# Two chained cross-attention blocks: output rows in two parts, the opening loads as steps of the list, and a new list

## The chip, the cores and the metric

The kernel runs on 8 cores of one Trainium2 chip. Each core handles 4 of the 32 batches; weights and constants are repeated on every core, and the cores exchange nothing. The metric is device time in microseconds (us) of the slowest core, as the median of several runs. Engine names: PE is TensorE (PEld its weight loads), DVE is VectorE, ACT is ScalarE, POOL is GpSimd, SP is SyncE, which here issues DMAs only.

## What is computed

Two cross-attention layers follow each other on the rows `x` of each batch (112 rows of 320), both against the same 375 context tokens of width 512. Each has 20 heads of width 16, scores over the text tokens and over the image tokens (separate softmaxes that are added), and a projection with bias and residual:

```python
# layer 0, per batch
q, k_text, v_text = x @ Wq, text @ Wk, text @ Wv          # text: 77 tokens
ip_k, ip_v = ip @ Wk_ip, ip @ Wv_ip                       # ip: the other 298 tokens
text_out = softmax(q_h @ k_h.T * scale) @ v_h             # by head
text_probs = softmax(q @ k_text.T * scale)                # over all heads at once
sem = (text_probs @ text) @ ip.T * scale
ip_out = (softmax(q_h @ ip_k_h.T * scale + 0.5 * sem) * spatial_mask) @ ip_v_h
x = (text_out + ip_out) @ Wout + bout + x
# layer 1: the same without sem; 367 text tokens, 8 image tokens under a mask made from 4 boxes per batch
```

## The kernel before

Everything is float32; products whose operands were split into a high and a low part (`hi`, `lo`) are three matmuls instead of one. The work of a core is a list of named steps, `ORDER`, written by hand. A step reads `batch.kind.arguments`. Every engine walks the same list in order and does what the step means to it; between engines there are only semaphores. So the list fixes the order of each engine's queue and not the time. The kinds that matter here:

- `weight.w`: the two halves of weight `w` are split. ScalarE casts each loaded half to `w_hi` (L532), VectorE subtracts to `w_lo` (L718; POOL does it for weights 5 to 7, L951). The loads come by SP (L431) into 7 stages of 320 KB, which are used in turn: load `n` waits until `n - 6` halves have been subtracted. `load.n` stands for one load.
- `ctx`, `kt`, `k.lay.m`, `v.lay.u`, `q.lay`: context split, text keys, keys, values, queries. `begin` in front of a step does the first half of its matmuls. `gram`, `tp`, `tpn`, `tpT`, `sem`, `semT` make `sem`. `next` loads the context and `xT` of a batch (L421, L424).
- `qs.lay.j`, `ks.lay.j`: stacking. DMAs (L383) copy quarters of the split queries and keys into `q_st` and `k_st`. SP issues `qs` of layer 0, `qs` of layer 1 for even j, and `ks` of layer 1; POOL the others. `masked` and `extra` are two further copies by SP. `qs` waits for the queries, `ks.1` for the layer before in the same buffer.
- `max.lay.h`: scores of a head for the maximum (TensorE L1121, then VectorE L794 to L799). `mT.lay.half` transposes the maxima, ScalarE scales them, and SP copies the rows into `q_st` (L403, `MAX_ROWS_BY = ("SP", "SP")`).
- `exp.lay.g.c`, `pv.lay.g`: scores again with the maximum in them (L1137), exponentials (ScalarE L603, L609; VectorE adds `sem`, L811), attention times values (L1160).
- `oT.lay.n` (three steps): the outputs are transposed back, and VectorE divides by the sums (`normalise`, L823 to L842). Text and image parts are in `hs` and `hs2`; at n = 2 the two are added, first 256 columns, then the other 64, and `hs_done` is raised.
- `hsT.lay`: TensorE transposes `hs` in three blocks of 128 columns, ScalarE copies them to `rowT` (L549). `out.lay`: three products with `wo` add up in one bank, and VectorE adds the residual (L855). Layer 0 then goes through `xT.1` and `q.1` into layer 1.
- `fill`: matmuls without use, beside the last batch. `warm`: five at the very start.

Steps named in `Ring.BACK` take three PSUM banks in turn, the others another three; a step claims its bank when the one before it in that bank has been read. SP's first issues are not in the list but stand ahead of it, as a fixed series: context, loads 0 to 3, constants, loads 4 and 5, `xT`, `Wq[0]`, loads 6 to 11. In layer 1 of batch b and layer 0 of batch b + 1 the list interleaves two batches.

## Time and profile before

| what | value |
|---|---|
| median of 3 runs (lowest, highest) | 302.35 us (302.13, 303.14) |
| the profiled execution: time, span of its slowest core | 301.1 us, 299.3 us |
| spans of the 8 cores | 294.3 to 299.3 us |
| busy share of the span: PE, PEld, DVE, ACT, POOL | 93%, 81%, 62%, 46%, 20% |
| chain that ended last, by engine | PE 72%, DVE 9%, DMA 5%, SP's queue 5%, ACT 5%, issue 2% |

How to read it: the rows further down are from the slowest core of that execution, in us from the start of its span. The span is shorter than the execution's time by what lies before its first and behind its last instruction, 1.8 us. Busy shares are averages over stages that differ; a wait counts only on the engine that sets the end at that place.

### The profile page before, as it was taken

What the parts mean: (1) busy time and instruction counts of PE and PEld (TensorE: products, weight loads), DVE (VectorE), ACT (ScalarE), POOL (GpSimd) and SP (SyncE); (2) the same over time, 40 slices, a digit from 0 to 9 for tenths busy, and PEclk for the clock granted to TensorE, in tenths of its full rate; (3) what the DMA queues carried; (4) which work ended last, traced back from release to release, by engine and by line L of the source; (5) the groups of instructions that cost most, each with busy time, mean ns of one, the idle gap of its engine ahead of it and who ended that gap; (6) DMA issues with size and microseconds to landing.
All of it is one profiled execution on the core that took longest, in us unless ns stands there. A gap on an engine that the chain in (4) does not pass through costs nothing.

```text
span 299.3 us, 7260 instructions; the slowest of 8 cores (294.3 to 299.3 us)
## 1 busy us (share of the span) xinstructions
...
## 2 busy tenths in 40 slices
...
GB/s 168 290 261 150 226 176 104 47 2 254 160 121 210 82 20 36 114 201 55 46 189 140 60 93 29 135 36 78 132 180 79 29 2 53 123 157 4 5 2 41
DMA packets 22052, 32.10 MB, mean 107 GB/s; under 512 B 5596, under 2 KB 17338, under 8 KB 22011
## 3 DMA queue, kind: packets, MB, share of 16 engines
...
q8 instruction: 23, 0.38, 0.5%
...
## 4 chain that ended last, share of the span: by engine, by line
PE 72%; DVE 9%; DMA 5%; SPq 5%; ACT 5%; issue 2%; POOL 1%; DVEq 0%; POOLq 0%
PE ring_banks L1007 42%; PE outputs_pair L1160 8%; PE ring_banks L1121 6%; PE ring_banks L1137 6%; PE ring_banks L1017 4%; DVE row_max L794 3%; SPq L383 3%; ACT prob L603 3%; DMA ctx_in<-in_ctxT_dram 2%; DMA xT_in<-in_xT_dram 2%; DVE prob L811 2%; PE ring_banks L1268 2%; PE outputs_pair L1121 1%; DMA k_st<-k_lo 1%; POOL w_lo L951 1%
## 5 line engine op out<-in xcount | busy, mean ns | idle before, releaser
L1007 PE MATMUL ring_banks<-w_hi,ctx_hi 128*125 128x320 f32 (+1 forms) x128 | 42.4, 331 | 5.0 <-issue 5.0
L1137 PE MATMUL ring_banks<-q_st,k_st 103*125 103x224 f32 x240 | 42.3, 291 | 2.0 <-DMA q_st<-max_rows 0.9
L1121 PE MATMUL ring_banks<-k_st,q_st 96*112 96x376 f32 (+1 forms) x130 | 38.1, 357 | 3.8 <-DMA q_st<-q_lo 1.8
L811 DVE TENSOR_TENSOR prob<-ring_banks,semT 125x448 f32<-125x448 f32 x60 | 34.2, 618 | 9.9 <-PE ring_banks L1137 8.5
L1007 PE MATMUL ring_banks<-w_lo,ctx_hi 128*125 128x320 f32 (+1 forms) x128 | 40.3, 315 | 0.0
L1007 PE MATMUL ring_banks<-w_hi,ctx_lo 128*125 128x320 f32 (+1 forms) x128 | 40.1, 313 | 0.0
L1137 PEld LDWEIGHTS ring_banks<-q_st,k_st 103*125 103x125 f32 x240 | 33.3, 188 | 7.8 <-issue 3.5
L1160 PE MATMUL outputs_pair<-prob,val 125*17 125x112 f32 x1280 | 37.3, 260 | 2.2 <-ACT prob L603 1.9
L603 ACT ACTIVATE prob<-prob 125x448 f32<-125x448 f32 x60 | 32.8, 577 | 12.2 <-DVE prob L811 12.2
L799 DVE CUSTOM_DVE_ANT_0 ring_banks<-ring_banks,sem_f 112x298 f32<-112x298 f32 x80 | 37.3, 466 | 0.0
L1160 PEld LDWEIGHTS outputs_pair<-prob,val 125*17 125x17 f32 x1280 | 28.5, 97 | 8.3 <-ACT prob L603 3.9
L383 POOL DMA_DIRECT2D q_st<-q_hi x16 | 8.8, 555 | 125.4 <-ACT q_hi L523 124.5
L609 ACT ACTIVATE prob<-ring_banks 125x448 f32<-125x448 f32 x60 | 29.5, 545 | 5.9 <-PE ring_banks L1137 5.5
L794 DVE TENSOR_REDUCE row_max<-ring_banks 112x2 f32<-112x734 f32 x25 | 22.9, 918 | 10.9 <-PE ring_banks L1121 10.7
L1007 PEld LDWEIGHTS ring_banks<-w_hi,ctx_hi 128*125 128x125 f32 (+1 forms) x128 | 23.8, 186 | 7.2 <-issue 6.1
L1121 PEld LDWEIGHTS ring_banks<-k_st,q_st 96*112 96x112 f32 (+1 forms) x130 | 20.7, 177 | 9.3 <-issue 4.3
L1007 PE MATMUL ring_banks<-ctx_hi,w_hi 128*128 128x298 f32 (+2 forms) x80 | 27.0, 337 | 0.0
L1007 PE MATMUL ring_banks<-ctx_lo,w_hi 128*128 128x298 f32 (+2 forms) x80 | 25.9, 323 | 0.0
L1007 PE MATMUL ring_banks<-ctx_hi,w_lo 128*128 128x298 f32 (+2 forms) x80 | 25.9, 323 | 0.0
L798 DVE TENSOR_REDUCE row_max<-ring_banks 112x1 f32<-112x77 f32 x80 | 18.6, 233 | 10.6 <-PE ring_banks L1121 10.4
L1007 PEld LDWEIGHTS ring_banks<-w_lo,ctx_hi 128*125 128x125 f32 (+1 forms) x128 | 23.9, 187 | 0.1
L1007 PEld LDWEIGHTS ring_banks<-w_hi,ctx_lo 128*125 128x125 f32 (+1 forms) x128 | 23.7, 185 | 0.1
...
## 6 DMA issues: line engine op xcount, KB each, us to landing
...
wq<-in_Wq_dram SPq DMA_DIRECT2D x2, 576.0 KB, 8.3
```

What stands on the lines that cost most here:

```text
L383: queue.dma_start(words(st)[32 * third:32 * third + 32, j:PAIRS:QUADS, :], part[32 * quad:32 * quad + 32, 0:n, :])\
L603: nc.scalar.activation(dst, dst, ACT.Exp).then_inc(prob_done, 1)
L609: nc.scalar.activation(dst, bank(b, "exp", 1, g, c)[0:CT, 0:GROUP_W], ACT.Exp).then_inc(free(b, "exp", 1, g, c), 1)
L794: nc.vector.tensor_reduce(row_max[:, text:text + 2], t[0:S, :, IP1:T], AX_X, ALU.max)
L798: nc.vector.tensor_reduce(row_max[:, text:text + 1], t[0:S, IP0:T], AX_X, ALU.max)
L799: nc.vector.tensor_tensor_reduce(t[0:S, 0:IP0], t[0:S, 0:IP0], sem_f[:, 0:IP0], 1.0, LEAST, ALU.add, ALU.max, row_max[:, image:image + 1]) ...
L811: nc.vector.tensor_tensor(prob[0:CT, n % 2, c * GROUP_W:(c + 1) * GROUP_W].rearrange("p (h s) -> p h s", h=4), bank(b, "exp", 0, g, c)[0:C ...
L1007: last = nc.tensor.matmul(dst, *terms[t], start=(t == 0), stop=(t == n - 1))
L1017: last = nc.tensor.transpose(dst, src, identf[0:n, 0:n])
L1121: last = nc.tensor.matmul(t[0:S, 0:TP], q_st[place][0:rows, p, r * S:r * S + S], k_st[place][0:rows, p, :], start=True, stop=True)
L1137: last = nc.tensor.matmul(t[0:CT, r * PAIR_W:r * PAIR_W + PAIR_W], k_st[place][0:K_EXP, p, c * CT:c * CT + CT], q_st[place][0:K_EXP, p, :] ...
L1160: last = nc.tensor.matmul(pv[n % 2][32 * j:32 * j + PV_W, a * S:a * S + S], val[0:CT, place_of(b, lay), u, h * PV_W:h * PV_W + PV_W], prob ...
```

## The change

The step `hsT.lay` becomes `hsT.lay.0` (columns 0 to 255 of `hs`, two transposes) and `hsT.lay.1` (the rest, one transpose), each with a bank and a copy to `rowT` of its own. `normalise` adds the first 256 columns after n = 1 and the other 64 after n = 2, each with its count of `hs_done`. `out` gets a first half, `begin.out`, which claims the bank and does two of the three products; `out` does the third. SP's fixed series shrinks to the first context load; all other early loads, the constants, `xT` and `Wq[0]` become steps (`load.n`, `consts`, `x`, `wq.0`) with places in the list. The whole list is laid out anew, with the same matmuls otherwise. The lines of the list stand shortened here:

```diff
--- before.py
+++ after.py
@@ -49 +49 @@
 ORDER = """
-0.ctx.0.0 0.ctx.0.1 0.qs.0.0 0.weight.0 0.ctx.0.2 0.warm.0 0.ks.0.0 0.weight.1 0.kt.0 0.weight.2 0.k.0.0 0.k.0.1 0.weight.3
-0.k.0.2 0.weight.4 0.q.0 0.v.0.0 0.gram.0 0.v.0.1 0.tp.0 0.tpn.0 0.begin.v.0.2 0.tpT.0 0.v.0.2 0.sem.0 0.semT.0 0.max.0.0
-0.load.15 0.max.0.1 0.max.0.8 0.ks.0.1 0.max.0.9 0.max.0.2 0.ks.0.2 0.max.0.3 0.weight.5 0.max.0.10 0.begin.k.1.0 0.qs.0.1
-0.max.0.11 0.max.0.4 0.load.13 0.begin.v.0.3 0.max.0.5 0.ones.0 0.qs.0.2 0.qs.0.3 0.v.0.3 0.load.12 0.max.0.6 0.load.14
...
-1.max.0.11 0.exp.1.1.2 1.max.0.4 0.pv.1.0 0.exp.1.2.0 1.max.0.5 1.max.0.6 0.exp.1.2.1 1.max.0.7 1.semT.0 0.exp.1.2.2
-1.qs.0.3 1.max.0.16 0.pv.1.1 1.max.0.17 0.exp.1.3.0 1.max.0.18 0.exp.1.3.1 0.exp.1.3.2 1.max.0.19 0.pv.1.2 1.mT.0.0 1.ks.1.0
-1.max.0.12 1.masked 0.exp.1.4.0 0.exp.1.4.1 1.max.0.13 0.exp.1.4.2 1.max.0.14 1.max.0.15 0.pv.1.3 0.pv.1.4 1.mT.0.1 0.oT.1.0
-1.exp.0.0.0 0.oT.1.1 1.exp.0.0.1 1.ks.1.1 1.exp.0.0.2 1.v.1.0 1.exp.0.1.0 1.exp.0.1.1 1.exp.0.1.2 0.oT.1.2 1.begin.v.1.1
...
-1.oT.0.2 2.q.0 1.kip 2.next 1.hsT.0 1.v.1.2 2.qs.0.0 2.qs.0.1 2.ctx.0.0 2.ctx.0.1 1.out.0 2.ctx.0.2 2.kt.0 1.xT.1 2.k.0.0
...
-1.exp.1.2.0 2.max.0.7 2.max.0.16 1.exp.1.2.1 1.exp.1.2.2 2.max.0.17 1.pv.1.1 2.mT.0.0 1.exp.1.3.0 1.exp.1.3.1 2.max.0.18
-2.max.0.19 1.exp.1.3.2 2.max.0.12 1.pv.1.2 2.max.0.13 2.kip 1.exp.1.4.0 1.exp.1.4.1 1.exp.1.4.2 2.max.0.14 2.max.0.15
...
-3.oT.1.2 2.out.1 3.hsT.1 2.store.1 3.store.1 3.out.1 2.fill.7.324
+0.ctx.0.0 0.load.1 0.ctx.0.1 0.weight.0 0.ctx.0.2 0.warm.0 0.consts 0.load.2 0.weight.1 0.kt.0 0.weight.2 0.load.0 0.k.0.0
+0.load.4 0.k.0.1 0.weight.3 0.k.0.2 0.weight.4 0.gram.0 0.q.0 0.load.3 0.load.8 0.v.0.0 0.v.0.1 0.tp.0 0.ks.0.0 0.tpn.0
+0.begin.v.0.2 0.ks.0.1 0.load.5 0.ks.0.2 0.tpT.0 0.v.0.2 0.load.7 0.load.6 0.sem.0 0.x 0.max.0.0 0.wq.0 0.load.9 0.qs.0.0
+0.max.0.1 0.max.0.8 0.semT.0 0.max.0.9 0.max.0.2 0.load.10 0.load.11 0.weight.5 0.qs.0.1 0.load.14 0.begin.k.1.0 0.max.0.3
+0.qs.0.2 0.max.0.10 0.max.0.11 0.begin.v.0.3 0.qs.0.3 0.load.15 0.max.0.4 0.load.12 0.max.0.5 0.v.0.3 0.ones.0 0.max.0.6
+0.max.0.7 0.load.13 0.max.0.16 0.k.1.0 0.mT.0.0 0.ks.0.3 0.weight.6 0.max.0.17 0.max.0.18 0.begin.k.1.1 0.max.0.19
...
+0.exp.1.2.2 1.qs.0.3 1.max.0.7 0.exp.1.3.0 1.max.0.16 0.pv.1.1 2.next 0.pv.1.2 1.mT.0.0 0.exp.1.3.1 1.max.0.17 1.ks.1.0
+1.max.0.18 0.exp.1.3.2 1.max.0.19 0.exp.1.4.0 0.exp.1.4.1 1.max.0.12 1.semT.0 1.max.0.13 0.exp.1.4.2 0.pv.1.3 1.max.0.14
+1.max.0.15 1.ks.1.1 0.pv.1.4 1.exp.0.0.0 1.mT.0.1 1.exp.0.0.1 1.exp.0.0.2 0.oT.1.0 1.exp.0.1.0 0.oT.1.1 2.qs.0.0 1.exp.0.1.1
+1.exp.0.1.2 1.v.1.0 0.oT.1.2 1.ks.1.2 1.exp.0.2.0 0.hsT.1.0 1.exp.0.2.1 1.ks.1.3 1.masked 1.pv.0.0 1.pv.0.1 1.begin.v.1.1
...
+2.max.0.7 2.ks.0.3 2.max.0.16 1.exp.1.3.0 1.exp.1.3.1 2.semT.0 2.max.0.17 2.max.0.18 1.exp.1.3.2 1.pv.1.2 2.mT.0.0 2.ks.1.0
+2.masked 2.max.0.19 2.ks.1.1 1.exp.1.4.0 2.max.0.12 1.exp.1.4.1 2.max.0.13 1.exp.1.4.2 2.max.0.14 2.ks.1.2 1.pv.1.3 2.kip
...
+3.exp.1.4.2 2.hsT.1.1 3.pv.1.3 3.pv.1.4 3.oT.1.0 3.oT.1.1 3.oT.1.2 2.begin.out.1 2.out.1 3.hsT.1.0 3.hsT.1.1 2.store.1
+3.store.1 3.begin.out.1 3.out.1 2.fill.7.324
@@ -111 +114 @@
 
     BACK = ("max", "mT", "oT", "hsT", "out", "xT")
     NO_BANK = ("begin", "pv", "store", "residual", "tpn", "ctx", "weight", "warm", "ip", "ones", "masks", "wo", "wq", "load",
-               "next", "qs", "ks", "masked", "extra", "kip")
+               "next", "x", "consts", "qs", "ks", "masked", "extra", "kip")
 
 
     PAIRED = ("max", 1)
@@ -122 +125 @@
         read = [(n, 1) for n in range(2 * each + 1)]
         self.slot, self.nth, self.before = {}, {}, {}
         for b, step in steps:
-            if step[0] in self.NO_BANK:
+            if step[:2] == ("begin", "out"):
+                step = step[1:]
+            if step[0] in self.NO_BANK or (b,) + step in self.slot:
                 continue
             width = 1
             if step[:2] == self.PAIRED:
@@ -409 +414 @@
                 stack(queue, k_st[place_of(b, lay)], k_stacked[lay], words(k_hi), j, quad, third)
             stack(queue, k_st[place_of(b, lay)], k_stacked[lay], words(k_lo), j, quad, 2)
 
+        def chunks_of(step):
+
+            return ((0, KC - 1), (KC - 1, KC))[step[2]] if step[0] == "hsT" else (0, KC)
+
         def all_periods(step_of_engine):
             for b, step in steps:
                 step_of_engine(b, step)
@@ -432 +441 @@
 
 
             load(0)
-            for n in range(0, 4):
-                load_weight(n)
-            sp.dma_start(consts[:, :], c_const).then_inc(const_loaded, 16)
-            for n in range(4, 6):
-                load_weight(n)
-            load_x(0)
-            sp.dma_start(wq[:, 0], Wq[0]).then_inc(wq_loaded[0], 16)
-            for n in range(6, len(LOADS) - 4):
-                load_weight(n)
 
             def scores_read(b):
 
@@ -491 +491 @@
                     for lay in range(2):
                         sp.dma_start(wo[:, lay], Wo[lay]).then_inc(wo_loaded[lay], 16)
                 elif kind == "wq":
-                    sp.dma_start(wq[:, 1], Wq[1]).then_inc(wq_loaded[1], 16)
+                    sp.dma_start(wq[:, step[1]], Wq[step[1]]).then_inc(wq_loaded[step[1]], 16)
+                elif kind == "consts":
+                    sp.dma_start(consts[:, :], c_const).then_inc(const_loaded, 16)
+                elif kind == "x":
+                    load_x(0)
                 elif kind == "load" and step[1] < len(LOADS):
                     load_weight(step[1])
                 elif kind == "next":
@@ -545 +549 @@
                 copy(text_k[:, :], bank(b, "kt", 0)[0:TP - IP0, 0:C]).then_inc(free(b, "kt", 0), 1)
 
             def rows_transposed(b, *step):
+                first, end = chunks_of(step)
                 act.wait_ge(*filled(b, *step))
-                copy(rowT[:, :, :], bank(b, *step)[:, 0:KC * S].rearrange("p (k s) -> p k s", k=KC)).then_inc(free(b, *step), 1)
+                copy(rowT[:, first:end, :], bank(b, *step)[:, first * S:end * S].rearrange("p (k s) -> p k s", k=end - first))\
+                    .then_inc(free(b, *step), 1)
 
             def keys(b, lay, m):
                 if m == 0 and b + lay > 0:
@@ -835 +841 @@
                     else:
                         last = nc.vector.tensor_tensor(dst, num[:, :, 0:DH], den, ALU.mult)
                 last.then_inc(free(b, *step), 1)
-                if n == 2:
+                if n > 0:
 
                     dve.wait_ge(*freed(b, *step))
-                    for part, dst in zip(hs2, (hs[:, 0:MOST * DH], hs[:, MOST * DH:C])):
-                        last = nc.vector.tensor_tensor(dst, dst, part, ALU.add)
-                    last.then_inc(hs_done, 1)
+                    dst = (hs[:, 0:MOST * DH], hs[:, MOST * DH:C])[n - 1]
+                    nc.vector.tensor_tensor(dst, dst, hs2[n - 1], ALU.add).then_inc(hs_done, 1)
 
             def last_outputs(g):
                 n = GROUPS * turn_of[B - 1, 1] + g
@@ -1172 +1177 @@
                 transposed(b, ("oT", lay, n), lambda t: [(t[0:S, e * P:e * P + P], att[:, g, a, :])
                                                          for e, (g, a) in enumerate(pieces)])
 
-            def output(b, lay):
-                evacuated(b, "hsT", lay)
-                if b == 0:
-                    pe.wait_ge(wo_loaded[lay], 16)
-                t = claim(b, "out", lay)
-                product(t[0:S, 0:C], [(rowT[:, k, :], wo[:, lay, k, :]) for k in range(KC)]).then_inc(full(b, "out", lay), 1)
+            def output(b, lay, half):
+                evacuated(b, "hsT", lay, half)
+                if half == 0:
+                    if b == 0:
+                        pe.wait_ge(wo_loaded[lay], 16)
+                    claim(b, "out", lay)
+                t = bank(b, "out", lay)
+                for k in range(*chunks_of(("hsT", lay, half))):
+                    last = nc.tensor.matmul(t[0:S, 0:C], rowT[:, k, :], wo[:, lay, k, :], start=(k == 0), stop=(k == KC - 1))
+                if half == 1:
+                    last.then_inc(full(b, "out", lay), 1)
 
             def rows_transposed(b, step, src):
-                transposed(b, step, lambda t: [(t[:, k * S:k * S + S], src[:, k * P:k * P + P]) for k in range(KC)])
+                first, end = chunks_of(step)
+                transposed(b, step, lambda t: [(t[:, k * S:k * S + S], src[:, k * P:k * P + P]) for k in range(first, end)])
 
             def image_tokens(b, step, name):
 
@@ -1232 +1243 @@
                 elif kind == "oT":
                     outputs_transposed(b, *step[1:])
                 elif kind == "hsT":
-                    pe.wait_ge(hs_done, turn_of[b, step[1]] + 1)
+                    pe.wait_ge(hs_done, 2 * turn_of[b, step[1]] + 1 + step[2])
                     rows_transposed(b, step, hs)
                 elif kind == "out":
-                    output(b, step[1])
+                    output(b, step[1], half)
                 elif kind == "tp":
                     text_scores(b)
                 elif kind == "tpT":
```


In the new list SP's steps come in this order up to the first row maxima: `load.1 consts load.2 load.0 load.4 load.3 load.8 load.5 load.7 load.6 x wq.0 load.9 qs.0.0 load.10 load.11 qs.0.1 load.14 qs.0.2 qs.0.3 load.15 load.12 load.13 mT.0.0`; around batch 1's layer 0: `2.next 1.mT.0.0 1.ks.1.0 1.ks.1.1 1.mT.0.1 2.qs.0.0 1.ks.1.2 1.ks.1.3 1.masked 1.extra 2.qs.0.1 1.qs.1.0`. Before, the latter read `1.mT.0.0 1.ks.1.0 1.masked 1.mT.0.1 1.ks.1.1 1.ks.1.2 1.ks.1.3 2.next 2.qs.0.0 2.qs.0.1 1.qs.1.0 1.extra`.

TensorE's steps from `mT.0.0` to the first scores, before and after: batch 1, `max.12`, two of `exp`, `max.13`, `exp`, `max.14`, `max.15`, two `pv`, `mT.0.1`, `oT.1.0` become five `exp`, seven `max`, `semT`, two `pv`; batch 2, six `exp`, six `max`, three `pv` become three `exp`, five `max`, two `pv`, `oT.1.0`. In every one of the eight places `begin.out` stands behind the second `hsT`.

## Rows read from the trace of the kernel before

**Rows 1.** Stretches: busy us (instructions) by engine, granted clock, DMA share, GB/s.
```profile
core 3: us, PE busy (x) PEld busy (x) DVE busy (x) ACT busy (x) POOL busy (x), PEclk, DMA share, GB/s
0.00:45.00 45.00, 33.20 (x173) 28.19 (x174) 23.50 (x79) 16.48 (x31) 18.59 (x28) 0.92 0.88 211
38.00:40.00 2.00, 1.49 (x7) 1.52 (x8) 1.06 (x5) 0.00 (x0) 1.86 (x3) 0.81 1.02 285
40.00:45.00 5.00, 4.73 (x22) 4.14 (x21) 3.08 (x23) 0.53 (x1) 1.29 (x3) 0.73 0.47 121
45.00:299.30 254.30, 244.04 (x2671) 215.31 (x2669) 162.94 (x495) 121.30 (x280) 42.54 (x81) 1.00 0.36 89
```

**Rows 2.** TensorE's timeline, opening: start, length, instruction, count, idle before and releaser.
```profile
12.47 0.52 PE L1007 MATMUL ring_banks<-w_hi,ctx_hi 128*78 128x320 f32 x1 [3.48 <-issue]
...
21.22 2.20 PE L1007 MATMUL ring_banks<-xT_in,wq 128*128 128x112 f32 x18
...
28.39 0.38 PE L1007 MATMUL ring_banks<-w_hi,ctx_hi 128*125 128x320 f32 x1 [1.54 <-issue]
...
38.51 0.73 PE L1121 MATMUL ring_banks<-k_st,q_st 96*112 96x376 f32 x3 [1.76 <-DMA q_st<-q_lo]
...
44.44 0.77 PE L1121 MATMUL ring_banks<-k_st,q_st 96*112 96x376 f32 x3 [0.27 <-DMA k_st<-k_lo]
```

**Rows 3.** TensorE's timeline, body.
```profile
113.97 0.27 PE L1017 MATMUL ring_banks<-consts,row_max 112*32 112x112 f32 x1
...
118.86 0.48 PE L1137 MATMUL ring_banks<-q_st,k_st 103*125 103x224 f32 x2 [0.93 <-DMA q_st<-max_rows]
...
135.24 2.26 PE L1007 MATMUL ring_banks<-xT_in,wq 128*128 128x112 f32 x18 [0.92 <-DMA xT_in<-in_xT_dram]
...
175.86 0.27 PE L1017 MATMUL ring_banks<-consts,row_max 112*32 112x112 f32 x1
...
181.23 0.48 PE L1137 MATMUL ring_banks<-q_st,k_st 103*125 103x224 f32 x2
...
256.02 0.51 PE L1017 MATMUL ring_banks<-consts,hs 112*128 112x112 f32 x3 [0.68 <-DVE hs L842]
```

**Rows 4.** SP's queue on the timeline: issue start and length.
```profile
6.35 0.78 SPq L441 DMA_DIRECT2D wq<-in_Wq_dram  x1
...
129.51 0.44 SPq L424 DMA_DIRECT2D xT_in<-in_xT_dram  x1
...
142.34 0.59 SPq L383 DMA_DIRECT2D q_st<-q_lo  x1
148.14 1.22 SPq L383 DMA_DIRECT2D q_st<-q_hi  x2
```

**Rows 5.** DMA issues, 0 to 60 us: KB each, median us to landing.
```profile
wq<-in_Wq_dram SPq DMA_DIRECT2D x1, 576.0 KB, 11.0
...
k_st<-val POOLq DMA_DIRECT2D x2, 102.8 KB, 10.8
...
x_mid<-in_x_dram ACTq DMA_DIRECT2D x1, 140.0 KB, 2.3
```

**Rows 6.** ScalarE's timeline, opening: casts of weight halves.
```profile
8.40 0.72 ACT L532 CAST w_hi<-prob 128x640 fp32r<-128x640 f32 x1 [0.36 <-DMA prob<-in_w_k_text_dram]
...
11.68 0.72 ACT L532 CAST w_hi<-prob 128x640 fp32r<-128x640 f32 x1 [0.22 <-DMA prob<-in_w_k_ip_dram]
...
24.86 0.73 ACT L532 CAST w_hi<-prob 128x640 fp32r<-128x640 f32 x1 [1.58 <-DMA prob<-in_w_v_text_dram]
```

**Rows 7.** VectorE's timeline, opening.
```profile
10.82 1.55 DVE L718 TENSOR_TENSOR w_lo<-prob,w_hi 128x640 fp32r<-128x640 f32 x2
...
27.79 0.50 DVE L777 SCALAR_TENSOR_TENSOR q_all_lo<-ring_banks,q_all_hi 128x336 fp32r<-128x336 f32 x1
```

**Rows 8.** All engines' timeline, the end.
```profile
293.18 0.22 DVE L842 TENSOR_TENSOR hs<-hs,tp 112x64 f32<-112x64 f32 x1
...
293.99 0.44 ACT L549 COPY rowT<-ring_banks 128x336 f32<-128x336 f32 x1 [4.33 <-PE ring_banks L1017]
...
294.49 1.87 PE L1007 MATMUL ring_banks<-wo,rowT 128*112 128x320 f32 x6 [0.53 <-ACT rowT L549]
```

73 lines of the change are left out of this document (37 added, 36 removed).

## The prediction, made before the changed kernel had run

> **What bounds the kernel now.** I read the stretches first. From 45 us to the end TensorE (PE) is busy 244.0 of 254.3 us at full clock; before 45 it is busy 33.2 of 45 [rows 1]. So 11.8 us of idle time lie in the opening and some 10 in all the rest, and a change that leaves the matmuls alone can win or lose only there. Next I read TensorE's timeline for the single waits. In the opening it waits 3.48 us ahead of the first weight product at 12.47, 1.54 ahead of 28.39, and 1.76 ahead of 38.51 [rows 2]; in the body no wait is much over 1 us [rows 3]. Last I read SP's queue, the landings and the other engines for what sets the opening. SP issued all early loads without a pause, Wq[0] at 6.35 [rows 4]. Wq[0] then needed 11.0 us to land, where 140 KB alone landed in 2.3 [rows 5]: the queue was full and the DMA engines set the pace. ScalarE waits for the weight halves: load 0 reaches it at 8.40, load 3 at 11.68, load 9 only at 24.86 [rows 6].
>
> **The change, part by part.** The sum is made against the profiled execution (301.1 us, of it 299.3 span). The median of the runs shown is 302.35, so 1.25 us are added at the end.
>
> *Maximum rows all by SP.* The diff does not touch MAX_ROWS_BY, which names SP twice before too. Worth nothing.
>
> *Opening, first weight.* Loads 0 to 3 reach ScalarE 3.28 us apart over three steps, 1.09 us per half of 320 KB [rows 6]. Load 0 is now behind loads 1 and 2 and the 67.5 KB of constants: 8.40 + 2 x 1.09 + 0.23 = 10.81. Two casts (0.72 each) and VectorE's second subtraction (1.55 for two [rows 7]) end near 13.1, against 12.37 now. TensorE starts kt about 0.7 us late (bounds 0 and 1.1, by how much VectorE, held until 10.82 by the context, still hides).
>
> *Opening, SP's queue.* The fixed series of issues becomes steps of the list, and load 8 stands seventh, behind loads 1, 2, 0, 4, 3 and the constants. It waits until both halves of weight 0 are subtracted, since stage 1 is reused. So SP stands still from about 4 to 13.2 us, and loads 5, 7, 6, x, Wq[0] and 9 stand behind it. Everything issued earlier has arrived by 10.81 + 2 x 1.09 = 13.0. An isolated transfer needs 2.3 us for 140 KB, of which 0.48 is data at the rate above, so 1.8 us pass before data, and the loads run dry until 15.0. Then come four halves (4.4 us), x (0.6), Wq[0] (2.0) and load 9 (1.1): Wq[0] at 21.9, load 9 at 23.0. That is the fast rate. The slow bound: from Wq[0] at 17.35 (6.35 + 11.0) to load 9 at 24.86 four halves took 1.88 us each. By it Wq[0] lands at 26.9 and load 9 at 28.8. I take 23.5 and 25.0, nearer the fast rate, since two copies by POOL shared the slow stretch [rows 5], and these now fall partly into the dry one.
>
> What wants them: q.0 began at 21.22 [rows 2]. It is late by 0.7 and now has gram ahead of it (12 matmuls, about 1.7), so it comes at 23.6, and Wq[0] at 23.5 is just in time. In return the 1.54 us wait goes: there v.0.1 had the bank of q.0, which VectorE gave back at 28.29 [rows 7], and with gram moved ahead it gets gram's bank. Text scores then follow q.0 by 2.0 us and two value units of 1.8, at 29.2; load 9 at 25.0 lets ScalarE (cast, gram, three query copies) and VectorE (1.5) through just by then. Now they come at 28.39 + 1.8 = 30.2. So 1.0 us would be won there. But heads 6 and 7 wait at 44.44 for a key stacking by POOL [rows 2], which stands behind weight 5, whose loads 10 and 11 are now issued only behind the first query stacking, near 30. I take the opening as +0.3 us; bounds -1.0 (all of it passes on) and, at the slow rate (q.0 3.3 us late, less the 1.0), +2.3.
>
> That the engines are shared shows in POOL's own copies of 103 KB, which needed 10.8 us in the full queue [rows 5]. The Trainium skill (DMA: Bandwidth & Descriptors, "Queues, rings and completion order") says that each engine goes round-robin by packets between the queue rows that have work. By it these copies, about 0.7 us at the rate above, would drain wholly while SP's row is dry, and the opening would come to -0.4 instead of +0.3; no row shows a dry stretch here.
>
> *SP's order in the body.* The loads of batch 2 (2.next) stand behind all of batch 1's key stackings now: x is issued at 129.51 [rows 4], and 2.q.0 waits 0.92 us for it at 135.24 [rows 3]. In the new list 2.next precedes 1.mT.0.0: -0.9 (bounds -0.9 and 0). In exchange 2.qs.0.0 stands ahead of 1.ks.1.2, 1.ks.1.3, 1.masked and 1.extra: eight issues of 0.61 us, 4.9 in all, come after it. SP has that time: it is done with 2.qs.0.1 at 142.9 and stands until 148.14 [rows 4]. Nothing, then (bound +1, where ScalarE's 2.k.0.0 waits for 1.ks.1.3 and holds the queries behind it).
>
> *From maxima to scores.* From 1.mT.0.0 (113.97) to the landing of its row maxima (118.86) 4.9 us pass, and TensorE's list fills 4.0 of them: the wait of 0.93 [rows 3]. The new list has two score steps, three heads and semT more in between, and one oT and one mT less: the wait goes, -0.9 (bounds -0.9 and 0). In batch 2 it is the other way round: 5.37 us lie between (175.86 to 181.23 [rows 3]), and the new list has three score steps (1.0), a head (0.25) and an attention step (0.9) less and one oT (0.5) more, about 3.7 of the 4.9 needed: a new wait of 1.2. VectorE's maxima slow these heads anyway, so I take +0.6 (bounds 0 and 1.2).
>
> *Rows in two parts.* The adding of 256 columns moves ahead of the last third's three instructions, and VectorE waits for itself once more. The last 64 columns then need one transpose and a copy of 112 elements instead of 336 (0.44 us [rows 8]). In the list begin.out always stands behind the second hsT, so the first two products do not run ahead of the second part of the rows; only its copy is hidden. Where other work covers this chain today nothing changes; the eight extra copies and waits fall on ScalarE and VectorE, busy 121 and 163 of the 254 us [rows 1], beside TensorE. If that cover fails, each costs some 0.3 us. At batch 3, layer 0, TensorE waits 0.68 us at 256.02 [rows 3] and then for the copy: -0.5 (bounds -0.9 and 0). At the end the product starts at 294.49, 1.1 us after the last add ended [rows 8]: its copy is partly ahead, -0.25 (bounds -0.5 and +0.2, the added wait).
>
> Sum: 0.3 - 0.9 - 0.9 + 0.6 - 0.5 - 0.25 = -1.65 us. 301.1 becomes 299.45, the median 302.35 becomes 300.7.
>
> **The rivals.**
> *A, slower: SP's stand at load 8.* The loads behind it land at the slow rate. It decides once Wq[0] lands after 23.6. At 26.9 q.0 waits 3.3 us and the opening costs +2.3. And the clock can fall behind such a wait: around and after the 1.76 us wait the granted clock was 0.81 in 38 to 40 and 0.73 in 40 to 45 us, between the levels of 1.2 and 2.4 GHz [rows 1, 2], which is 0.19 x 2 + 0.27 x 5 = 1.7 us lost. So +2.3 to +4.0, with the rest -1.95: 302.7 to 304.4, say 303.6. For it: the engines were full until 24 us. Against it: what shared them comes elsewhere. The Trainium skill (TensorE: Matmul & The Clock Gate, "What's actually happening") has the throttled clock as the default and activity as what lifts it; by that rule the fall would follow, and the trace agrees.
>
> *B, no change: the waits come back elsewhere.* Each wait won is under 1 us and a new list makes its own: 2.exp.0.0.0 takes its full 1.2, 2.qs.0.0 costs 0.5, the split only 0.25. Then 0.3 - 1.8 + 1.2 + 0.5 - 0.25 = -0.05: about 302.3. For it: only one of its waits is covered by a measured slack.
>
> *C, faster than I say.* The opening's 1.0 us passes on: -1.0 in place of +0.3, 299.4. Against it speaks the stacking behind weight 5.
>
> **How the numbers follow.** A change within 0.3% (0.9 us) is about what a measurement of this kernel can't tell from none. My forecast 0.44 (299.6 to 301.8 by itself), A 0.21, B 0.21, C 0.14. Faster: 0.42 of the forecast and C, 0.56; same: the forecast's other 0.02 and 0.18 of B, 0.20; slower: A and the 0.03 left of B, 0.24. The range reaches down to C's end and up to A's middle: 299.0 to 303.6.
>
> **What would show it.** Right: SP's issue of load 8 near 13 us and of x near 15; the first weight product near 13.2; Wq[0] landing by 24; no wait ahead of v.0.1; none for x at 2.q.0 nor for the row maxima at 1.exp.0.0.0, and one under 1.2 us at 2.exp.0.0.0; the last product about 0.25 us closer to the last add. Wrong: a wait of over 1 us for Wq[0], or a granted clock under full between 24 and 35 us; heads 6 and 7 of batch 0 later than 45; ScalarE standing at 2.k.0.0 long enough to hold TensorE; waits of over 1 us at new places of the body.

## The result, and the profile after

The changed kernel takes 314.7 us (median of five runs, 313.45 to 315.7) beside 302.4 of the kernel before: a ratio of 1.039, 95% interval 1.034 to 1.044. I had forecast 300.7, within 299.0 to 303.6. In what follows ratios are to the kernel before on the same chip; a few disturbed runs are left out of them, so that a median need not be the ratio times 303.

The stretches of the profiled execution (312.8 us of span, core 6):

```profile
core 6: us, PE busy (x) PEld busy (x) DVE busy (x) ACT busy (x) POOL busy (x), PEclk, DMA share, GB/s
0.00:45.00 45.00, 30.25 (x150) 26.03 (x151) 19.63 (x54) 15.88 (x30) 15.99 (x25) 0.86 0.72 182
10.00:20.00 10.00, 5.85 (x27) 5.73 (x28) 5.07 (x7) 3.65 (x6) 5.52 (x7) 0.66 0.42 126
44.00:50.00 6.00, 6.00 (x23) 5.97 (x24) 3.22 (x17) 0.00 (x0) 3.19 (x5) 0.55 0.66 163
45.00:312.80 267.80, 253.91 (x2694) 224.59 (x2692) 167.41 (x520) 122.18 (x289) 44.78 (x85) 0.98 0.35 89
165.00:170.00 5.00, 4.98 (x26) 4.82 (x25) 3.11 (x10) 0.83 (x3) 4.94 (x11) 0.66 0.90 222
```

The kernel before, from 10 to 20 us (core 3):

```profile
10.00:20.00 10.00, 7.53 (x44) 7.38 (x45) 6.80 (x10) 4.57 (x9) 5.79 (x8) 0.83 1.00 266
```

Until 45 us TensorE ran 150 matmuls where it ran 173 [rows 1], and between 10 and 20 us the DMA engines, full in the kernel before, were busy 0.42. Behind 45 us the granted clock is no longer full throughout. TensorE's opening and body, beside [rows 2, 3]:

```profile
14.15 0.53 PE L1012 MATMUL ring_banks<-w_hi,ctx_hi 128*78 128x320 f32 x1 [5.21 <-issue]
...
24.65 0.44 PE L1012 MATMUL ring_banks<-ctx_hi,w_hi 128*128 128x376 f32 x1 [3.01 <-DVE w_lo L724]
...
30.07 2.16 PE L1012 MATMUL ring_banks<-xT_in,wq 128*128 128x112 f32 x18
...
43.85 0.63 PE L1126 MATMUL ring_banks<-k_st,q_st 96*112 96x376 f32 x1 [2.08 <-DMA q_st<-q_lo]
...
53.05 1.28 PE L1126 MATMUL ring_banks<-k_st,q_st 96*112 96x376 f32 x3 [2.67 <-DMA k_st<-k_lo]
...
66.42 0.45 PE L1142 MATMUL ring_banks<-q_st,k_st 103*125 103x224 f32 x2
...
128.56 0.48 PE L1142 MATMUL ring_banks<-q_st,k_st 103*125 103x224 f32 x2
...
144.90 2.16 PE L1012 MATMUL ring_banks<-xT_in,wq 128*128 128x112 f32 x18
...
163.66 0.57 PE L1126 MATMUL ring_banks<-k_st,q_st 101*112 101x376 f32 x2 [1.32 <-issue]
...
203.68 0.48 PE L1142 MATMUL ring_banks<-q_st,k_st 103*125 103x224 f32 x2 [0.32 <-DMA q_st<-max_rows]
```

The first score step of the kernel before was:

```profile
56.98 0.46 PE L1137 MATMUL ring_banks<-q_st,k_st 103*125 103x224 f32 x2
```

The first query product starts at 30.07 (it was 21.22), heads 6 and 7 wait until 53.05 (44.44), and the first score step comes at 66.42, 9.4 us later than in the kernel before; by the median of the eight cores it is 8.9 us (64.4 against 55.5). From there to the end 246.4 us pass on this core, 242.3 before. So some 9 us of the loss are there by the first score step and 4 come after it. The waits for x and for the first row maxima of batch 1 (128.56, 144.90) are gone, as forecast; a new one stands at 163.66.

SP's queue, beside [rows 4]: the last issue ahead of the stand, load 8, x and Wq[0].

```profile
4.14 0.61 SPq L440 DMA_DIRECT2D prob<-in_w_k_ip_dram  x1
14.08 0.33 SPq L440 DMA_DIRECT2D prob<-in_w_v_text_dram  x1
...
16.10 1.95 SPq L433 DMA_DIRECT2D xT_in<-in_xT_dram  x1
18.09 0.59 SPq L494 DMA_DIRECT2D wq<-in_Wq_dram  x1
```

ScalarE, beside [rows 6]: the casts of load 5 and load 9, and one of batch 2's keys in the body.

```profile
23.01 0.72 ACT L536 CAST w_hi<-wo 128x640 fp32r<-128x640 f32 x1 [4.32 <-DMA wo<-in_w_k_text_dram]
...
29.84 0.73 ACT L536 CAST w_hi<-prob 128x640 fp32r<-128x640 f32 x1 [0.29 <-DMA prob<-in_w_v_text_dram]
...
157.00 0.47 ACT L564 CAST k_hi<-ring_banks 128x376 fp32r<-128x376 f32 x1 [3.65 <-DMA k_st<-k_lo]
```

Load 5, on which the keys of TensorE's list depend, comes only at 23; I had it at 17.2. The end, beside [rows 8]:

```profile
306.94 0.22 DVE L848 TENSOR_TENSOR hs<-hs,tp 112x64 f32<-112x64 f32 x1
...
307.53 0.50 ACT L554 COPY rowT<-ring_banks 128x224 f32<-128x224 f32 x2 [4.42 <-PE ring_banks L1022]
...
307.98 1.84 PE L1188 MATMUL ring_banks<-wo,rowT 128*112 128x320 f32 x6 [0.39 <-ACT rowT L554]
```

From the last add's end (307.16) to the product 0.82 us pass, where it was 1.09.

### The profile page after: what moved, and what is told of

Same layout as the page of the kernel before. It is cut to its first block, busy times and chain, and to the rows that moved or that the text cites. A ratio compares the mean times of both kernels' runs of the same rounds, so it can differ in the third digit from the quotient of the medians.

```text
span 312.8 us, 7276 instructions; the slowest of 8 cores (307.1 to 312.8 us)
## 1 busy us (share of the span) xinstructions
PE 284.2 (91%) x2842; PEld 250.6 (80%) x2842; DVE 187.0 (60%) x573; ACT 138.1 (44%) x319; POOL 60.8 (19%) x109
## 4 chain that ended last, share of the span: by engine, by line
PE 70%; DMA 9%; ACT 6%; DVE 6%; SPq 3%; issue 2%; POOL 2%; ACTq 0%; DVEq 0%; POOLq 0%
PE ring_banks L1012 34%; PE outputs_pair L1165 8%; PE ring_banks L1126 7%; PE ring_banks L1142 7%; PE ring_banks L1022 5%; PE ring_banks L1188 4%; ACT prob L609 3%; DMA wo<-in_w_k_text_dram 3%; DMA prob<-in_w_k_text_dram 3%; POOL w_lo L956 2%; DMA k_st<-k_lo 2%; PE outputs_pair L1126 2%; DVE row_max L800 2%; DVE prob L817 2%; DMA prob<-in_w_v_text_dram 1%
## 5 line engine op out<-in xcount | busy, mean ns | idle before, releaser
L1126 PE MATMUL ring_banks<-k_st,q_st 96*112 96x376 f32 (+1 forms) x130 | 40.4, 375 | 9.3 <-issue 3.1
L1142 PEld LDWEIGHTS ring_banks<-q_st,k_st 103*125 103x125 f32 x240 | 34.0, 188 | 6.1 <-issue 2.0
L1126 PEld LDWEIGHTS ring_banks<-k_st,q_st 96*112 96x112 f32 (+1 forms) x130 | 21.7, 187 | 16.3 <-issue 9.6
L1012 PE MATMUL ring_banks<-ctx_hi,w_hi 128*128 128x298 f32 (+2 forms) x80 | 28.1, 351 | 3.0 <-DVE w_lo L724 3.0
L1012 PE MATMUL ring_banks<-ctx_lo,w_hi 128*128 128x298 f32 (+2 forms) x80 | 27.0, 337 | 0.0
L1012 PE MATMUL ring_banks<-ctx_hi,w_lo 128*128 128x298 f32 (+2 forms) x80 | 26.9, 337 | 0.0
```

The source lines that it names most:

```text
L1012: last = nc.tensor.matmul(dst, *terms[t], start=(t == 0), stop=(t == n - 1))
L1126: last = nc.tensor.matmul(t[0:S, 0:TP], q_st[place][0:rows, p, r * S:r * S + S], k_st[place][0:rows, p, :], start=True, stop=True)
L1142: last = nc.tensor.matmul(t[0:CT, r * PAIR_W:r * PAIR_W + PAIR_W], k_st[place][0:K_EXP, p, c * CT:c * CT + CT], q_st[place][0:K_EXP, p, :] ...
```

## The experiments

Eighteen kernels ran. Most edits move names in the list; unchanged names between are left out.

### First: stand, loads, list, split

e1_no_stand, in the changed kernel's list:

```diff
-0.load.8
 0.load.5
-0.load.7
 0.load.6
 0.x
 0.wq.0
+0.load.7
+0.load.8
 0.load.9
```

> The changed kernel with loads 7 and 8 (the two that wait for a stage) moved behind Wq[0] in the list; load 0 stays behind load 2 and the constants, loads 10 and 11 stay behind the first query stacking. Theory (SP's stand at load 8 makes the opening): Wq[0] lands by 19, the first query product starts near 24 instead of 29, the first score step near 58 to 60, and the time is 304 to 307. Rival 1 (load 0 late and loads 10, 11 late, whose weight 5 holds the last key stacking of POOL): the first score step stays near 64 and the time is 311 to 314. Rival 2 (the list and the row split in the body cost it): 312 or more.

Measured 1.0201 (1.0128 to 1.0274), some 6 us over the kernel before: between the theory and its rivals. Wq[0] was issued at 7.74 instead of 18.09 and the first query product started at 24.21, but what follows it stayed late (TensorE's timeline of this run):

```profile
24.21 2.16 PE L1012 MATMUL ring_banks<-xT_in,wq 128*128 128x112 f32 x18
...
39.16 0.62 PE L1126 MATMUL ring_banks<-k_st,q_st 96*112 96x376 f32 x1 [3.58 <-DMA q_st<-q_lo]
...
47.73 1.28 PE L1126 MATMUL ring_banks<-k_st,q_st 96*112 96x376 f32 x3 [2.27 <-DMA k_st<-k_lo]
```

e2_old_loads, at the head of the changed kernel's list, with these names taken out where they stood:

```diff
+0.load.0 0.load.1 0.load.2 0.load.3 0.consts 0.load.4 0.load.5 0.x 0.wq.0
+0.load.6 0.load.7 0.load.8 0.load.9 0.load.10 0.load.11
```

> The changed kernel with SP's opening issues in the order of the kernel before (loads 0 to 3, constants, loads 4, 5, x, Wq[0], loads 6 to 11, then the rest of the list). Theory: all of the opening's 9 us come back, and the last stretch's 1.7 us stay: 303 to 305. Rival 1: the same, 303 to 305 (it parts from the theory in the run before). Rival 2 (body and split): 310 or more. What I forecast of the body alone (-1.9) would give 300 to 301.

Measured 1.0101 (1.0070 to 1.0132). With SP's opening undone 3 us are left, a little over the theory's 303 to 305 and far from the 300 to 301 that I gave the body. TensorE's one large wait is for heads 6 and 7:

```profile
44.54 0.97 PE L1126 MATMUL ring_banks<-k_st,q_st 96*112 96x376 f32 x2 [5.28 <-DMA k_st<-k_lo]
```

e3_before_new_loads, in the kernel before:

```diff
-            for n in range(0, 4):
-                load_weight(n)
+            load_weight(1)
             sp.dma_start(consts[:, :], c_const).then_inc(const_loaded, 16)
-            for n in range(4, 6):
+            for n in (2, 0, 4, 3, 8, 5, 7, 6):
                 load_weight(n)
             load_x(0)
...
-            for n in range(6, len(LOADS) - 4):
+            for n in range(9, len(LOADS) - 4):
                 load_weight(n)
```

> The kernel before with SP's fixed series in the changed kernel's order (load 1, constants, loads 2, 0, 4, 3, 8, 5, 7, 6, x, Wq[0], 9), but loads 10 and 11 still straight behind load 9, and nothing else changed. Theory: SP stands at load 8 until 13 to 14 us, Wq[0] lands after 26, the time is 309 to 312. Rival 1 without its late loads 10 and 11: 303 to 305. Rival 2: 302 to 303.

Measured 1.0133 (1.0082 to 1.0185), some 4 us: between the theory and its rivals, so the stand alone can't be the 9 us.

e4_split_alone, the kernel before with the changed functions, and so for every batch and layer:

```diff
-0.hsT.0
+0.hsT.0.0 0.hsT.0.1
...
-0.out.0
+0.begin.out.0 0.out.0
```

> The kernel before with the output rows in two parts (both parts and the claim of the bank in the place of the one step before) and nothing else changed. Theory: what I forecast for the split, -0.75, is within reach but most of it needs the new places in the list: 301.5 to 302.8. Rival 2 (the added copies and waits cost 1 to 2 us at the places without cover): 303 to 305.

Measured 1.0026 (0.9992 to 1.0061): no change that can be told, and a gain of at most 0.1%; so most of the 0.75 us that I forecast for the split is not there in the places of the old list.

### Second: heads 6 and 7, and POOL's copies

e5_keys_first, POOL's steps in the changed kernel's list:

```diff
 0.ks.0.2
+0.ks.0.3
 0.weight.5
-0.ks.0.3
 0.weight.6
```

> The changed kernel with the last key stacking of layer 0, batch 0 (0.ks.0.3, heads 6 and 7) moved on POOL ahead of weight 5's subtraction; SP's loads as in the changed kernel. Theory now (two waits of the same size: SP's stand, then heads 6 and 7, whose stacking stands behind weight 5 and lands at 53 us behind three loads): TensorE's 2.67 us wait at heads 6 and 7 goes and the half clock after it, 3.5 to 4.5 us less than the changed kernel, ratio to the kernel before 1.023 to 1.028. Rival (all of the cost is the stand; the second wait is only its echo and comes back at weight 5's keys): 0 to 1 us less, ratio 1.035 to 1.039.

Measured 1.0350 (1.0281 to 1.0420): the rival's number, but not its reason. The wait did go: the first score step came at 61.3 (median of the cores) against 64.4. Most of it was given back in batch 2, where TensorE now waited 1.3 to 2.4 us by core for row maxima that had cost the changed kernel 0.1 to 0.7, and the clock fell on all eight cores behind 150 us, on four in the changed kernel (TensorE on core 1 of this run):

```profile
198.44 0.48 PE L1142 MATMUL ring_banks<-q_st,k_st 103*125 103x224 f32 x2 [2.01 <-DMA q_st<-max_rows]
```

e6_copies_late, POOL in the changed kernel:

```diff
-            pool.wait_ge(aux_loaded, 16)
-            for lay in range(2):
-                pool.dma_start(words(k_st[lay])[AUX:K_EXP, :, :], aux_in[:, lay:lay + 1, :].to_broadcast([NMASK + 2, PAIRS, TP]))\
-                    .then_inc(aux_stacked, 16)
...
                     stack_k(nc.gpsimd, b, 0, step[2])
+                    if b == 0 and step[2] == 2:
+                        pool.wait_ge(aux_loaded, 16)
+                        for lay in range(2):
+                            pool.dma_start(words(k_st[lay])[AUX:K_EXP, :, :], aux_in[:, lay:lay + 1, :].to_broadcast([NMASK + 2, PAIRS, TP]))\
+                                .then_inc(aux_stacked, 16)
```

> The changed kernel with POOL's two copies of 103 KB (k_st from val) issued behind 0.ks.0.2 (near 36 us) instead of at 14.6 us. Theory (they share the engines and slow SP's packets between 20 and 25 us): load 5 lands at 21 to 22 instead of 23.0, Wq[0] at 26 to 27 instead of 29.1, and the time is 1.5 to 3 us less, ratio 1.029 to 1.034. Rival (SP's own restart and the rate of the weights set it, the copies do not matter): Wq[0] within 0.7 us of 29.1, ratio 1.036 to 1.042.

Measured 1.0492 (1.0427 to 1.0556), slower than theory and rival both said. On the slowest core load 5 was cast at 22.93, no sooner than in the changed kernel; but the cores differ. From load 8's issue to load 5's landing there passed, in us:

| core | 0 | 1 | 2 | 3 | 4 | 5 | 6 | 7 | median |
|---|---|---|---|---|---|---|---|---|---|
| changed kernel | 7.9 | 8.5 | 8.2 | 10.0 | 7.6 | 7.1 | 8.9 | 9.8 | 8.3 |
| e6_copies_late | 5.1 | 9.2 | 7.2 | 4.2 | 8.3 | 5.1 | 4.7 | 5.6 | 5.3 |

In the five other kernels with both the stand and the copies in the opening (e3, e5, e11, e15, e18) the medians are 8.2 to 8.9. So the copies make some 3 us of the late restart, and without them the first query product starts at 25.2 instead of 28.9 (medians of the cores). This was lost again, and more, near 35 us, where the copies now met the query stackings: SP took 5.28 us to issue one load, which took 0.66 in the changed kernel (SP's queue, then TensorE's timeline, on the slowest core):

```profile
36.05 5.28 SPq L440 DMA_DIRECT2D prob<-in_w_v_text_dram  x1
```

```profile
42.77 1.02 PE L1127 MATMUL ring_banks<-k_st,q_st 96*112 96x376 f32 x3 [3.25 <-issue]
46.11 0.62 PE L1127 MATMUL ring_banks<-k_st,q_st 96*112 96x376 f32 x1 [1.41 <-DMA q_st<-q_lo]
55.67 0.77 PE L1127 MATMUL ring_banks<-k_st,q_st 96*112 96x376 f32 x3 [3.82 <-DMA k_st<-k_lo]
```

e7_old_loads_keys_first, which is e2_old_loads with the move of e5_keys_first:

> The changed kernel with the old order of SP's opening issues and 0.ks.0.3 ahead of weight 5 on POOL. The run with the old order alone came to 1.0101 with a 5.28 us wait for heads 6 and 7. Theory: this wait and the half clock behind it (some 2 us) go, up to where weight 5 to 7 are next: 3 to 5 us less, ratio 0.994 to 1.000, and what is left of the list's cost is the last stretch's 1.8 us. Rival (the list's order of heads costs it, the wait only moves to weight 5 or 6): ratio 1.006 to 1.010.

Measured 1.0079 (1.0024 to 1.0134): the rival's number, but not its reason. The first score step came at 51.9 (median of the cores), 3.6 us before the kernel before, and the end still 2 us after it. So the body takes some 6 us, and in the profile there are three places: the first heads of 1.max.1 and of 3.max.1, and batch 2's second half of scores. The stretches of core 3:

```profile
150.00:155.00 5.00, 4.21 (x24) 4.08 (x25) 3.30 (x9) 0.41 (x2) 4.83 (x10) 0.79 0.85 216
155.00:160.00 5.00, 5.00 (x31) 4.91 (x30) 2.90 (x6) 1.09 (x3) 2.54 (x5) 0.87 0.73 179
190.00:195.00 5.00, 2.96 (x18) 2.71 (x17) 0.62 (x1) 1.62 (x4) 0.00 (x0) 0.88 0.27 62
195.00:200.00 5.00, 5.00 (x51) 3.66 (x50) 2.66 (x5) 2.92 (x7) 0.00 (x0) 0.78 0.00 0
```

The granted clock (the first number behind the engines, a mean of the levels of 2.4 GHz, 1.00, and 1.2 GHz, 0.50, which is called half clock here) falls after each: the waits were 1.38 us at 150.77 and 2.04 at 192.51.

e8_before_keys_copies, the kernel before with the move of e5_keys_first, the copies behind 0.ks.0.3 and 0.ones.0 behind 0.max.0.7:

> The kernel before with 0.ks.0.3 ahead of weight 5 on POOL, POOL's two copies of 103 KB behind it instead of at 17.5 us, and the columns of ones behind head 7. Theory (the copies slow the opening's loads): the text scores come 0.5 to 1.5 us sooner and the whole is 0.5 to 2 us less, ratio 0.993 to 0.998. Rival (the copies are hidden): 0.998 to 1.002.

Measured 1.0107 (1.0057 to 1.0157): neither. The copies met the query stackings here too (SP's two issues for the second stacking took 3.88 and 4.38 us), and one wait of 7.08 us for them stands at 43.72 in place of the 1.76 at 38.51 [rows 2].

### Third: the body's waits, and the best kernel

The three moves, as SP's steps follow each other:

```diff
-2.qs.0.1 1.qs.1.0 2.qs.0.2 1.qs.1.2
+1.qs.1.0 1.qs.1.2 2.qs.0.1 2.qs.0.2
...
-2.ks.1.1 2.ks.1.2 2.extra 2.mT.0.1
+2.mT.0.1 2.ks.1.1 2.ks.1.2 2.extra
...
-3.extra 3.ks.1.3 3.masked 3.qs.1.0
+3.masked 3.extra 3.ks.1.3 3.qs.1.0
```

e9_best_waits_out, which is e7_old_loads_keys_first with them:

> The changed kernel with the old order of SP's opening issues, 0.ks.0.3 ahead of weight 5, and three moves in SP's order of the body: 2.qs.0.1 and 2.qs.0.2 behind 1.qs.1.2 (for the wait of 1.0 to 1.5 us at 1.max.1.0), 2.ks.1.1, 2.ks.1.2 and 2.extra behind 2.mT.0.1 (1.3 to 2.4 us at batch 2's second half of scores), 3.masked ahead of 3.extra (0.4 to 2.3 us at 3.max.1.0). The run without these three came to 1.0079 although its first score step came 3.6 us earlier than in the kernel before. Theory (three waits of the new list, each with a stretch at half clock on some cores, give that back): ratio 0.983 to 0.993, no granted clock under full behind 70 us. Rival (the waits come back at the next step): 1.002 to 1.008.

Measured 0.9906 (0.9876 to 0.9936): some 1% faster than the kernel before, within the theory's range. One of the three waits stayed, 1.33 us at 149.80 on the slowest core, with half clock behind it on three cores.

e10_copies_behind_weight5, the same with POOL's copies moved once more:

> The same with POOL's two copies of 103 KB behind weight 5's subtraction (near 38 us) instead of at 15 us, and the columns of ones behind head 15. Theory (the copies slow the opening's loads, and here they meet only loads 12, 13 and 15): 1 to 2 us less than without, ratio 0.978 to 0.988. Rival (they collide there too, as behind 0.ks.0.2): the same or up to 3 us more.

Measured 0.9943 (0.9912 to 0.9975): no gain. In none of the three places tried did these copies do better than in their old one.

e11_body_moves, the changed kernel with the three moves:

> The changed kernel with the three moves of the body alone; its opening as it is. Theory: the wait of 1.32 us at 1.max.1.0, its half clock (some 1.7 us) and the smaller waits go: 2 to 3.5 us less than the changed kernel, ratio 1.028 to 1.033. Rival (the whole cost is the opening's): 1.036 to 1.040.

Measured 1.0259 (1.0223 to 1.0296), 4 us less than the changed kernel, a little more than the theory's 2 to 3.5. The wait at 1.max.1.0 stayed (1.17 us on the slowest core), but no core was at half clock behind 70 us, where four of the changed kernel's were.

e12_body_moves_no_stand, which is e1_no_stand with the three moves:

> The same with loads 7 and 8 behind Wq[0], so that SP doesn't stand. Against the run before it this is the price of the stand alone, without the body's waits to give it back in: theory 4.5 to 5.5 us less, ratio 1.010 to 1.018. Rival (half of it, since heads 6 and 7 are late for weight 5 anyway): 2 to 3 us less.

Measured 1.0138 (1.0098 to 1.0177): by its ratio within the theory's range; but the step from the run before, the price of the stand, is 3.7 us, between the two.

### Fourth: the table completed

e13_no_stand_keys is e12_body_moves_no_stand with the move of e5_keys_first:

> The run with the body's three moves and no stand (1.0138), and 0.ks.0.3 ahead of weight 5 on POOL too. Load 0 still behind load 2 and the constants, loads 10 and 11 still behind the first query stacking. Theory: the stacking behind weight 5 is worth some 3 us here: 1.002 to 1.006. Rival (with loads 10 and 11 late, weight 5's own keys are next and take its place): 1.010 to 1.014.

e14_old_loads_body is e9_best_waits_out without that move:

> The changed kernel with SP's old opening order and the body's three moves, 0.ks.0.3 behind weight 5 as in the changed kernel. Between 1.0101 (without the moves) and 0.9906 (with the keys first too). Theory: the moves are worth 0.010 to 0.013 and the keys the rest, 1.0 to 2.5 us: 0.996 to 1.000. Rival (all of the gain is the keys'): 1.006 to 1.010.

e15_stand_keys_body is e11_body_moves with it:

> The changed kernel with the body's moves (1.0259) and 0.ks.0.3 ahead of weight 5; SP stands at load 8. Theory: the 3.1 us that the keys gained at the first score step, and that the body's waits took back before, stay: 1.014 to 1.019. Rival: 1.023 to 1.027.

e16_no_stand_keys_loads10 is e13_no_stand_keys with one more move:

```diff
 0.load.9
+0.load.10 0.load.11
 0.qs.0.0
...
-0.load.10 0.load.11
 0.qs.0.1
```

> The first of these four with loads 10 and 11 straight behind load 9, so that only the places of load 0 and the constants differ from the best run (0.9906). Theory (load 0 behind loads 1, 2 and the constants costs the 2 us by which the first product starts later, and loads 10, 11 cost nothing more once the keys are first): 0.996 to 1.000, and within 0.003 of the first of these four. Rival (loads 10 and 11 set it): 0.004 or more below the first of these four.

All with the three moves of the body:

| SP's opening | keys behind weight 5 | keys first |
|---|---|---|
| as changed | 1.0259 | 1.0176 (1.0116 to 1.0235) |
| loads 7, 8 behind Wq[0] | 1.0138 | 1.0037 (1.0008 to 1.0067) |
| and loads 10, 11 behind load 9 | not run | 0.9909 (0.9880 to 0.9937) |
| the old order | 1.0034 (1.0002 to 1.0067) | 0.9906 |

The theory held for e13 and e15; e14 came out between its two; in e16 the rival won. Load 0's place costs nothing that these runs can tell (0.9909 against 0.9906), and loads 10 and 11 cost 0.0128, 3.9 us. Two loads of 320 KB between the first query stacking and the second keep the second from landing: TensorE waits 0.3 to 3.0 us for it by core in e13, at most 0.5 in e16. TensorE's timeline of e13_no_stand_keys, then of e16_no_stand_keys_loads10:

```profile
40.60 0.62 PE L1126 MATMUL ring_banks<-k_st,q_st 96*112 96x376 f32 x1 [2.83 <-DMA q_st<-q_lo]
```

```profile
37.30 0.63 PE L1126 MATMUL ring_banks<-k_st,q_st 96*112 96x376 f32 x1 [0.47 <-DMA q_st<-q_lo]
```

In the first the clock is half behind that wait (its stretches):

```profile
40.00:45.00 5.00, 4.40 (x15) 4.41 (x16) 2.26 (x11) 0.23 (x1) 2.06 (x2) 0.50 0.70 168
```

### Fifth: the term that I had put at nothing

One move in SP's order, in e9_best_waits_out (e17_best_queries_last) and alone in the changed kernel (e18_queries_last_alone):

```diff
-2.qs.0.0 1.ks.1.2 1.ks.1.3
+1.ks.1.2 1.ks.1.3 2.qs.0.0
```

> The run with the body's three moves, the old loads and the keys first (0.9906), and 2.qs.0.0 behind 1.ks.1.3 in SP's order. There the wait at 1.max.1.0 stayed (0.5 to 1.3 us, half clock after it on three cores), since ScalarE's cast for 2.k.0.0 stood 4.18 us for the stacking of 1.ks.1.3, which stood behind 2.qs.0.0, and the queries of 1.q.1 stood behind that cast. Theory: ScalarE's stand falls below 1.5 us, the wait at 1.max.1.0 goes, no half clock behind 70 us, 0.7 to 2.5 us less: ratio 0.983 to 0.988. Rival (the stacking of the queries is late for another reason, SP or the engines): 0.989 to 0.992.

Measured 0.9880 (0.9841 to 0.9919): the best time of all, 299.6 us, though its interval holds 0.9906 too. The wait at 1.max.1.0 is gone, and no core shows less than full clock between 70 and 295 us.

> The changed kernel with this one move alone (2.qs.0.0 behind 1.ks.1.3). What I had put at nothing, with a bound of +1. Theory: ScalarE's stand of 3.65 us and the 1.0 to 1.3 us at 1.max.1.0 go on all cores, with the half clock behind it on four: 1.2 to 3 us less than the changed kernel, ratio 1.029 to 1.035. Rival: 1.037 to 1.041.

Measured 1.0306 (1.0259 to 1.0353): 2.5 us less than the changed kernel, within the theory's range. ScalarE's stand is 1.35 us and no longer for a stacking, and the wait at 1.max.1.0 is gone; as in e5_keys_first a part came back in batch 2, on TensorE 40 us later. ScalarE's row, then TensorE's:

```profile
151.25 0.47 ACT L564 CAST k_hi<-ring_banks 128x376 fp32r<-128x376 f32 x1 [1.35 <-PE ring_banks L1048]
...
199.39 0.76 PE L1142 MATMUL ring_banks<-q_st,k_st 103*125 103x224 f32 x2 [2.19 <-DMA q_st<-max_rows]
```

## Why the prediction was wrong, step by step

Taken away one after the other, the parts cost, in ratios and in us of 303: the body's moves 1.039 to 1.0259 (4.0), the stand to 1.0138 (3.7), the keys behind weight 5 to 1.0037 (3.1), loads 10 and 11 to 0.9909 (3.9), load 0 to 0.9906 (0.1). Each carries 1.2 to 1.9 us of uncertainty, and the order matters: the stand is worth 5.7 with all the other waits in (e1_no_stand), and the keys 1.2 in e5_keys_first, 2.5 in e15_stand_keys_body, 3.9 with the old loads.

**The opening, +0.3, is the step that failed.** The first score step came 8.9 us late (medians of the cores). Three parts of the opening cost 10.7 (3.7 + 3.1 + 3.9), in a list that without them brings that step 2.7 to 3.6 us ahead of the kernel before (e9_best_waits_out, e7_old_loads_keys_first), where I had seen a gain of 1.0.

*The stand's dry stretch.* SP issued load 8 at 14.08 (I said 13.2) and x at 16.10 (15). I took 1.8 us from issue to data, from an isolated transfer [rows 5], and had load 5 at 17.2. It came at 23.01, 5.8 us later. From there to load 9 (29.84) 6.8 us passed, and I had given them 7.8. So what follows load 5 was sized about right.

The restart was not: from load 8's issue to load 5 I had 4.0 us, and it took 8.3 (median of the cores). Of the 4.3 that were missing 3.0 are POOL's copies, since without them it is 5.3 (e6_copies_late). I had them "partly" in the dry stretch, but they were issued at 14.56, half a us behind load 8, and shared the restart. By the Trainium skill (DMA: Bandwidth & Descriptors, "Queues, rings and completion order"), engines going round-robin between rows with work, POOL's copies would have drained in a dry stretch; the trace does not show that: issued when they were, they took 10.9 us. What makes the other 1.3 us is open, and so is what the stand would cost without the copies. Rival A named the stand, and its price of 2.3 to 4.0 holds the 3.7 that it costs once the body's waits are out, though its slow bound for load 9 (28.8) was still too early; the other two parts it did not have.

*Loads 10 and 11.* I saw that they stood behind the first query stacking, and counted only what weight 5 would suffer. I did not ask what they do to the stackings behind them on the same queue: 2.08 us of wait at 43.85, and a clock of 0.55 from 44 to 50.

*Heads 6 and 7.* I named the wait for this stacking and let it cancel a gain of 1.0. It was the later of two chains, and it moved with weight 5 to 53.05. With the old loads it costs as much (1.0034 against 0.9906): the new list brings TensorE to these heads earlier than the old one, and the stacking did not move.

*Right in the opening:* the wait ahead of v.0.1 is gone, and load 0's place is worth nothing, though the first product is 1.7 us later (I said 0.7, at most 1.1) and the first score step 1.9 (54.7 in e16 against 52.8 in e9, medians of the cores).

**SP's order in the body.** The wait for x went, as said (-0.9). "In exchange ... nothing (bound +1, where ScalarE's 2.k.0.0 waits for 1.ks.1.3 and holds the queries behind it)" was wrong: just that bound came true. ScalarE's cast stood 3.65 us for that stacking, TensorE 1.32 at 1.max.1.0, and the clock fell to 0.66 behind it. It is worth 2.5 us alone. I had measured SP's slack at its old place; but 2.qs.0.0 waits for a product of TensorE, and what stands behind it waits along: SP issued nothing from 132.94 to 148.52, and the stackings of 1.ks.1.2 and 1.ks.1.3 only then.

**From maxima to scores.** The wait in batch 1 is gone, as said. That in batch 2 came not at 2.exp.0.0.0 but at the second half of the scores, 0.32 us in the changed kernel; it grows to 1.3 to 2.4 by core where waits ahead of it are taken out (e5, e7, e18). I did not see the third place, 3.max.1.0, where 3.masked now stands right ahead of the queries (0.4 to 1.9 us by core in the changed kernel).

**Rows in two parts.** At the end -0.27 (1.09 to 0.82), as said (-0.25); at batch 3, layer 0, the split alone leaves 0.42 of the wait of 0.68 (-0.26, and I said -0.5). The whole, 1.0026, does not show the -0.75; where it went I did not find, and in the new list the split was not run apart.

**The clock.** Rival A had 1.7 us for one fall of the clock. The Trainium skill (TensorE: Matmul & The Clock Gate, "What's actually happening") takes the throttled clock as the default that activity lifts; the traces agree, and more often than I had allowed: between 70 and 295 us no core of the kernel before is below full clock, and four cores of the changed one are, behind waits of 1.0 to 1.3 us and one of 1.9.

## What to carry to other kernels

An issue that can wait, put into a queue, takes its wait to everything behind it: price a move by the waits of what it is moved ahead of, and look for each consumer of what now stands behind. A bulk load between two small stackings of one queue is paid by the second. When several waits lie in series, each hides the next: the keys taken away alone gave 1 us, all together 15; read the price of a wait with the later ones out, and try the version without all of them. Where the cores differ, read a time on all of them: the slowest core of e6_copies_late shows no gain at load 5, the median core 3 us.

## What the runs showed of the chip

- Behind the empty stretch of SP's queue two halves of 320 KB were there 8.3 us after the issue of the first (median of the cores, 7.1 to 10.0), with two copies of 103 KB by POOL issued within 0.9 us of it, and 5.3 (4.2 to 9.2) without these; in the full queue halves follow each other in 1.09 [rows 6]. Eight cores start again at about the same time here; whether that makes the rest was not tried.
- Behind a wait of 1.32 us in a stretch that is else full the granted clock was 0.66 in 165 to 170 us. Cores with the same wait differ: in the changed kernel one fell behind 0.98 us, another did not behind 1.12, and in e17_best_queries_last one did not behind 1.41.
- The same two issues of row maxima let TensorE go 1.2 us after the second was issued in the changed kernel and 2.9 after in e5_keys_first (core 1 of both). Why was not found.
